# Head of a fused attention kernel: weight splits on other engines, first loads from two queues, V projection behind Q's

### What is the reference?

```python
# 16 batches; x (512 x 512), ctx (120 x 512); 8 heads of 16
Qh, Kh, Vh = heads(x @ W_q), heads(ctx @ W_k), heads(ctx @ W_v)
attn = softmax(Qh @ Kh.T / sqrt(16))
X    = x + concat(attn @ Vh) @ W_o
h    = relu(X @ w1.T + b1)
Y    = h @ w2.T + b2 + X
out  = Y + softmax(Y @ ctx.T) @ ctx
```

### Which lines change?

ScalarE makes the high parts of wo, w1 and w2, after its work on q and v of batch 0. GpSimd makes the low parts of w1 (ahead of x's) and of w2 (in four chunks); VectorE keeps the low part of wo alone. wq and batch 0's x are issued from ScalarE's queue, the other loads from SyncE's, with wv and what follows it behind a wait for x's third chunk, and w1 ahead of batch 1's x. The V projection of batch 0 comes behind Q's and uses the bank `late[0]`; the first rank matmuls no longer wait for v, the first products with v do.

```diff
 SyncE
-            sp.dma_start(wk[:, :, :], wk_d).then_inc(kv_weights_loaded, 16)
+            sp.dma_start(wk[:, :, :], wk_d).then_inc(wk_loaded, 16)
             load_early_keysT(0)
-            sp.dma_start(wv[:, :, :], wv_d).then_inc(kv_weights_loaded, 16)
-            sp.dma_start(wq[:, :, :], wq_d).then_inc(wq_loaded, 16)
-            for c in range(CHUNKS):
-                sp.dma_start(xT[0][:, c, :], xT_d[0, :, c, :]).then_inc(first_x_loaded[c], 16)
             sp.dma_start(pair_rows[:, :], pair_rows_d).then_inc(masks_loaded, 16)
             sp.dma_start(max_rows[:, :], max_rows_d).then_inc(masks_loaded, 16)
+            sp.wait_ge(first_x_loaded[CHUNKS - 2], 16)
+            sp.dma_start(wv[:, :, :], wv_d).then_inc(wv_loaded, 16)
...
             sp.dma_start(b2[:, :], b2_d).then_inc(small_loaded, 16)
+            sp.dma_start(w1T[:, :, :], w1T_d).then_inc(w1_loaded, 16)
             load_x(1, 1)
-            sp.dma_start(w1T[:, :, :], w1T_d).then_inc(ffn_loaded, 16)
+            sp.dma_start(w2T[:, :, :], w2T_d).then_inc(w2_loaded, 16)
             sp.wait_ge(v_mm, 1)
             load_early_keysT(1)
             load_late_keysT(0)
-            sp.dma_start(w2T[:, :, :], w2T_d).then_inc(ffn_loaded, 16)
 GpSimd
             build_k(0)
+            pool.wait_ge(w1_split, 1)
+            nc.gpsimd.tensor_tensor(w1T_lo[:, :, :], w1T[:, :, :], w1T_hi[:, :, :].bitcast(fp32), SUB).then_inc(w1_split, 1)
...
                     split_x(a + 1, p)
                 if not has_late:
-                    pool.wait_ge(ffn_loaded, 32)
-                    nc.gpsimd.tensor_copy(w2T_hi[:, :, :], w2T[:, :, :]).then_inc(w2_split, 1)
                     pool.wait_ge(w2_split, 1)
-                    nc.gpsimd.tensor_tensor(w2T_lo[:, :, :], w2T[:, :, :], w2T_hi[:, :, :].bitcast(fp32), SUB).then_inc(w2_split, 1)
-                    pool.wait_ge(w2_split, 2)
+                    for c in range(CHUNKS):
+                        nc.gpsimd.tensor_tensor(w2T_lo[:, c, :], w2T[:, c, :], w2T_hi[:, c, :].bitcast(fp32), SUB).then_inc(w2_split, 1)
+                    pool.wait_ge(w2_split, 1 + CHUNKS)
 ScalarE
+            act.dma_start(wq[:, :, :], wq_d).then_inc(wq_loaded, 16)
+            for c in range(CHUNKS):
+                act.dma_start(xT[0][:, c, :], xT_d[0, :, c, :]).then_inc(first_x_loaded[c], 16)
             act.wait_ge(wq_loaded, 16)
...
             round_k(0)
+            stack_q(0)
             copy_v(0, first_batch=True)
-            stack_q(0)
+            act.wait_ge(small_loaded, 16 * 4)
+            nc.scalar.copy(wo_hi[:, :], wo[:, :]).then_inc(wo_split, 1)
+            act.wait_ge(w1_loaded, 16)
+            nc.scalar.copy(w1T_hi[:, :, :], w1T[:, :, :]).then_inc(w1_split, 1)
+            act.wait_ge(w2_loaded, 16)
+            nc.scalar.copy(w2T_hi[:, :, :], w2T[:, :, :]).then_inc(w2_split, 1)
 VectorE
             def split_wo():
-                dve.wait_ge(small_loaded, 16 * 4)
-                nc.vector.tensor_copy(wo_hi[:, :], wo[:, :]).then_inc(wo_split, 1)
                 dve.wait_ge(wo_split, 1)
                 nc.vector.tensor_tensor(wo_lo[:, :], wo[:, :], wo_hi[:, :].bitcast(fp32), SUB).then_inc(wo_split, 1)
-                def split_w1():
-                    dve.wait_ge(ffn_loaded, 32)
-                    nc.vector.tensor_copy(w1T_hi[:, :, :], w1T[:, :, :]).then_inc(w1_split, 1)
-                    dve.wait_ge(w1_split, 1)
-                    nc.vector.tensor_tensor(w1T_lo[:, :, :], w1T[:, :, :], w1T_hi[:, :, :].bitcast(fp32), SUB).then_inc(w1_split, 1)
...
                     split_wo()
-                    split_w1()
                 merge_heads()
 TensorE
-            pe.wait_ge(kv_weights_loaded, 32)
+            pe.wait_ge(wk_loaded, 16)
             project_k(0, first_batch=True)
-            project_v(0, first_batch=True)
             pe.wait_ge(wq_split, 2)
             project_q(0, range(CHUNKS), first_batch=True)
+            project_v(0, first_batch=True)
...
-                        pe.wait_ge(v_copied, a + 1)
+                        if has_late:
+                            pe.wait_ge(v_copied, a + 1)
...
                 def weigh_values(odd):
+                    if not has_late:
+                        pe.wait_ge(v_copied, 1)
...
-                        pe.wait_ge(w2_split, 2)
+                        pe.wait_ge(w2_split, 1 + CHUNKS)
```

More of the change, by code:

```diff
@@ L132, in cross_attention_ffn_attention @@
         masks_loaded = sem("masks_loaded")
-        kv_weights_loaded = sem("kv_weights_loaded")
+        wk_loaded = sem("wk_loaded")
+        wv_loaded = sem("wv_loaded")
         wq_loaded = sem("wq_loaded")
         small_loaded = sem("small_loaded")
-        ffn_loaded = sem("ffn_loaded")
+        w1_loaded = sem("w1_loaded")
+        w2_loaded = sem("w2_loaded")
         first_x_loaded = [sem(f"first_x_loaded{c}") for c in range(CHUNKS)]
@@ L349, in copy_v @@
                     act.wait_ge(pv_mm, 2 * n)
-                halves = early[0][0:KEYS, 0:PROJ].rearrange("k (pair odd d) -> k pair odd d", odd=2, d=HEAD_DIM)
+                halves = (late[0] if first_batch else early[0])[0:KEYS, 0:PROJ].rearrange("k (pair odd d) -> k pair odd d", odd=2, d=HEAD_DIM)
                 pairs = v_ones[:, :, :].rearrange("k (pair odd) c -> k pair odd c", odd=2)
@@ L382, in relu @@
                     act.wait_ge(up_mm, CHUNKS * b + c + 1)
-                    if first and c == 0:
-                        act.wait_ge(small_loaded, 16 * 4)
                     if c >= 2 or not first:
@@ L708, in project_v @@
             def project_v(n, first_batch=False):
-                if not first_batch:
+                if first_batch:
+                    pe.wait_ge(wv_loaded, 16)
+                else:
                     pe.wait_ge(x1_done, CHUNKS * (n - 1) + 1)
                 for c in range(CHUNKS):
-                    last = nc.tensor.matmul(early[0][0:KEYS, 0:PROJ], early_keysT[:, c, :], wv[:, c, :],
+                    last = nc.tensor.matmul((late[0] if first_batch else early[0])[0:KEYS, 0:PROJ], early_keysT[:, c, :], wv[:, c, :],
                                             start=c == 0, stop=c == CHUNKS - 1)
                 last.then_inc(v_mm, 1)
-            pe.wait_ge(kv_weights_loaded, 32)
+            pe.wait_ge(wk_loaded, 16)
             project_k(0, first_batch=True)
-            project_v(0, first_batch=True)
             pe.wait_ge(wq_split, 2)
             project_q(0, range(CHUNKS), first_batch=True)
+            project_v(0, first_batch=True)
             def step(pair, p, has_late=True, has_early=True, first=False, has_next=True):
```

### What did one profiled run look like?

One profiled execution on the slowest core, in us unless ns is written; L12 is line 12 of the kernel. 1 busy time (PEld: TensorE's weight loads), 2 busy tenths in 40 slices (PEclk: granted clock), 3 DMA queues, 4 the chain that ended last, 5 costly groups with the idle time before them and its releaser, 6 DMA issues.

```text
span 729.7 us, 10819 instructions
## 1 busy us (share of the span) xinstructions
PE 697.9 (96%) x3708; PEld 565.2 (77%) x3708; DVE 545.0 (75%) x833; ACT 368.9 (51%) x759; POOL 213.3 (29%) x135
## 2 busy tenths in 40 slices
PE   4569999999999999999999999999999999999996
PEld 4347787878878787887878788787878878787786
DVE  4986887767788777778877777887777788774823
ACT  4436365654636565463656546365654636565321
POOL 1631333332133333213333331333323133330200
PEclk9579999999999999999999999999999999999998
DMA  8110040310404021040402203040220404020011
GB/s 309 50 31 42 14 143 1 89 69 14 142 13 142 0 88 67 13 142 13 142 0 90 66 13 142 10 145 0 85 71 13 142 8 148 1 84 2 28 45 57
DMA packets 20835, 48.83 MB, mean 67 GB/s; under 512 B 2768, under 2 KB 8016, under 8 KB 18640
## 3 DMA queue, kind: packets, MB, share of 16 engines
q1 hardware_dynamic: 20816, 48.58, 19.9%
HBM read 31.79 MB, written 16.78 MB: 67 GB/s over the span
## 4 chain that ended last, share of the span: by engine, by line
PE 92%; DVE 4%; issue 1%; ACT 1%; DMA 1%; POOL 0%; SPq 0%; DVEq 0%; POOLq 0%
PE late L683 17%; PE late L684 17%; PE late L685 17%; PE late L840 8%; PE early L762 4%; PE early L743 4%; PE early L683 3%; PE early L685 3%; PE early L684 3%; PE odds L683 2%; PE odds L685 2%; PE odds L684 2%; PE evens L770 2%; PE odds L770 2%; PE evens L705 2%; PE early L712 2%
## 5 line engine op out<-in xcount | busy, mean ns | idle before, releaser
L331 POOL TENSOR_TENSOR x1T_lo<-x1T,x1T_hi 128x512 fp32r<-128x512 f32 x64 | 82.8, 1324 | 203.9 <-ACT x1T_hi L427 203.9
L310 POOL TENSOR_TENSOR xT_lo<-xT,xT_hi 128x2048 fp32r<-128x2048 f32 x15 | 69.2, 4612 | 233.3 <-DVE xT_hi L504 233.3
L683 PE MATMUL late<-x1T_hi,w1T_hi 128*128 128x512 f32 x256 | 103.3, 404 | 0.4 <-POOL x1T_lo L331 0.3
L684 PE MATMUL late<-x1T_lo,w1T_hi 128*128 128x512 f32 x256 | 101.6, 397 | 0.0
L685 PE MATMUL late<-x1T_hi,w1T_lo 128*128 128x512 f32 x256 | 101.3, 396 | 0.0
L526 DVE TENSOR_TENSOR hT_lo<-hT,hT_hi 128x512 fp32r<-128x512 f32 x64 | 44.0, 687 | 75.0 <-ACT hT_hi L388 75.0
L683 PE MATMUL late<-hT_hi,w2T_hi 128*128 128x512 f32 (+1 forms) x248 | 98.7, 398 | 0.0
L685 PE MATMUL late<-hT_hi,w2T_lo 128*128 128x512 f32 (+1 forms) x248 | 97.2, 392 | 0.0
L684 PE MATMUL late<-hT_lo,w2T_hi 128*128 128x512 f32 (+1 forms) x248 | 96.9, 391 | 0.0
L387 ACT ACTIVATE hT<-late,b 128x512 f32<-128x512 f32 x64 | 44.0, 688 | 95.7 <-PE late L685 95.3
L522 DVE TENSOR_REDUCE neg_max<-early 128x4 f32<-128x480 f32 x128 | 75.1, 650 | 2.7 <-PE early L743 2.2
(11 more groups left out here) (135 smaller groups left out, 1399.9 us busy)
## 6 DMA issues: line engine op xcount, KB each, us to landing
outT_dram<-outT SPq DMA_DIRECT2D x64, 256.0 KB, 2.2
xT<-xT_dram SPq DMA_DIRECT2D x15, 1024.0 KB, 6.5
early_keysT<-ctxT_dram SPq DMA_DIRECT2D x16, 240.0 KB, 3.1
late_keysT<-ctxT_dram SPq DMA_DIRECT2D x16, 240.0 KB, 2.5
keys<-ctx_dram SPq DMA_DIRECT2D x16, 240.0 KB, 3.5
xT<-xT_dram SPq DMA_DIRECT2D x4, 256.0 KB, 6.5
x2T<-w1T_dram SPq DMA_DIRECT2D x1, 1024.0 KB, 8.5
outT<-w2T_dram SPq DMA_DIRECT2D x1, 1024.0 KB, 11.6
```

Source lines behind the costliest of these rows:

```text
L310: nc.gpsimd.tensor_tensor(xT_lo[:, :, :], xT[p][:, :, :], xT_hi[:, :, :].bitcast(fp32), SUB).then_inc(x_split, 1)
L331: nc.gpsimd.tensor_tensor(x1T_lo[:, c, :], x1T[:, c, :], x1T_hi[:, c, :].bitcast(fp32), SUB).then_inc(x1_split, 1)
L683: nc.tensor.matmul(out, w_hi, m_hi, start=first and n == 0, stop=False)
L684: nc.tensor.matmul(out, w_hi, m_lo, start=False, stop=False)
```

### How long did it take before?

| | |
|---|---|
| time, median of 3 runs | 730.28 us |
| span of the profiled execution | 729.7 us |
| TensorE matmul busy | 697.9 us (96%) |
| VectorE busy | 545.0 us (75%) |
| ScalarE busy | 368.9 us (51%) |
| GpSimd busy | 213.3 us (29%) |
| TensorE busy, 20 to 32 us | 9.24 of 12.00 us |
| TensorE busy, 32 to 41 us | 0.28 of 9.00 us |
| VectorE busy, 20 to 41 us | 20.92 of 21.00 us |
| TensorE busy, 58 to 70 us | 12.00 of 12.00 us |

### What did the forecast say?

VectorE was taken to limit the head, TensorE the rest from about 58 us. Gains of 6.8 + 1 = 7.8 us less 2.0 us of costs gave 5.8 us: 730.3 - 5.8 = 724.5 us, range 720.5 to 728.0.

### What happened to the run time?

Change in run time: -1.0%.

The changed kernel took 722.23 us (median of 4 runs, 720.78 to 723.21) against 729.0 us before (727.6 to 731.0): ratio 0.9896, 95% interval 0.9869 to 0.9923, so about 1% or 7 us faster. The spans of the two profiled executions are 729.7 and 721.2 us, 8.5 us apart. Slow executions are left out of all the ratios: one of the kernel with only GpSimd's split of w2 moved took 782.0 us, at a mean granted clock of 0.84, and one of the kernel before took 1399.44 us.

The account below looks back on a forecast made before the run.

Parts of the forecast that it names:

- The wait that it named: Head, before the merge: VectorE's splits of wo and w1 delay it from 32.77 to 39.58 us, 6.8 us of pure waiting.
- VectorE beside GpSimd's longer train: Head, about 21 to 36 us: wo_lo and the merge's first operations stretch beside GpSimd's splits, a cost of 1.5 us.
- Earlier loads: Start of the head: earlier issue of wq and x brings the Q projection about 1 us forward.
- the prediction allowed 0.5 us: Head, ScalarE: some 6 us of added roundings in an idle stretch of 5.65 us, up to 0.5 us late.
- its slower case: Head: VectorE queues behind GpSimd, w2's late landing holds ScalarE; merge near 42 us, 733 us; chance of slower 0.05.
- The new wait ahead of wv: Loads in the head: the wait leaves the DMA queues empty for a moment, a cost given no size.
- Saved in the head reaches the end nearly whole: From about 58 us TensorE sets the pace, so the head's saving should reach the end nearly whole.

### Why was the prediction right, and where it was not?

The prediction was 724.5 us, from 720.5 to 728.0; measured were 722.23 us. It said that VectorE's splits of wo and w1 kept the merge of the heads waiting, and that the change would take that away for 5.8 us in all; between the medians of all runs it was 6.8 us (729.0 to 722.23), between the two profiled executions 8.5. The wait that it named was there and is gone; what made the splits so long it saw only in part. That the sum came so close is in part luck: 1.5 us of cost did not come, 1 us of gain from the loads did not reach the merge, and 1.6 us behind the merge, in these two executions, stood nowhere in it.

*The main cause: the merge no longer waits for VectorE.* It began at 32.67 us in place of 39.58, 6.9 us sooner, and the 8.5 us from there to x1 stayed. Before, the products with v that its first operation reads were done at 32.28 us and it waited 7.3 us for VectorE; the prediction counted 6.8 us, from even_numer's end at 32.77, but only the merge's second operation reads that. After, these products were done at 32.59 us and the merge began 0.08 us later. With the moved splits alone and all loads as before the kernel took 0.9912 of the time (0.9877 to 0.9947; merge at 32.92 us), with the new loads and the V projection alone 0.9973 (0.9954 to 0.9991; merge at 36.76). The whole change gave 0.9896. So the splits carry most of it. Alone the loads give about 2 us; what they add to the moved splits is not shown, as the merge came only 0.25 us earlier with both and the intervals of the two times overlap.

*What the splits' train was made of: read too simply.* The prediction counted w1's 2.91 and 6.47 us as time the split "took", and saw GpSimd's hand only in wo_lo's 4.92 us. Most of those times was standing: when only GpSimd's split of w2 was moved out of the way, w1's two parts took 1.22 and 2.29 us on the same engine, the merge began at 33.15 us, and the kernel took 0.9936 of the time (0.9912 to 0.9959). So the 20.3 us from the maxima to the merge held some 6 us in which VectorE stood behind GpSimd's split of w2. wo_lo's standing, 4.92 us for 0.68, came on top of that and stayed in that kernel (4.91). Taking w1 off VectorE and taking w2's split off its side were two ways to the same gain.

*VectorE beside GpSimd's longer train, put at 1.5 us on wo_lo and the merge: it cost nothing there.* wo_lo took 0.68 us, having begun before GpSimd's next subtraction (which then took 4.93 us, not 4.60). The first operation of the merge took 0.75 us and the two reciprocals 3.53, while GpSimd was at w2_lo; before, with GpSimd idle, they took 0.74 and 3.52. What was stretched was the rounding of batch 1's x, 4.08 us for 1.22. GpSimd's subtraction behind it waited 1.16 us for it, the merge did not. The Trainium skill, page "SBUF — State Buffer", section "Who interferes with whom", has the rule: VectorE's copies in their two-port mode contend with GpSimd, and its instructions with two SBUF inputs with a GpSimd instruction that reads SBUF; whoever issued first holds the ports for its whole instruction; an instruction with at most one SBUF input, outside the two-port modes, does not contend. The traces agree: the merge reads one input from PSUM, the reciprocal has one input; w1_lo has two from SBUF, and before it ended 2.15 us after GpSimd's w2_lo did (39.66 against 37.51).

*Earlier loads, put at 1 us: twice that at the start, nothing at the merge.* The first Q matmul came at 8.39 us for 10.34, the maxima 1.97 us earlier. But even_numer ended at 32.52 us for 32.77, only 0.25 us earlier, and the products with v that the merge waits for were done 0.31 us later. 1.3 us went to ScalarE standing before w2's rounding (w2 landed at 22.5 us; the maxima, transposed at 23.14, were copied at 24.45), where the prediction allowed 0.5 us and put it down to ScalarE's work; w2's late landing stood only in its slower case. The work itself was over-counted: the three roundings took 4.4 us (0.63 + 1.91 + 1.90), not some 6. With w2's load issued ahead of batch 1's x the stand was gone and the copy followed 0.03 us after the transposes. Another 1.0 us went to TensorE's clock: the products with v ran at a granted clock of 0.50 (its lower level, 1.2 GHz) until about 32 us and took 3.33 us from first to last, while before it had risen to 1.00 (2.4 GHz) by 31 and they took 2.32.

*The new wait ahead of wv, named as a cost and put at nothing: none shows.* The DMA engines' busy share from 5 to 10 us was 0.61 for 0.95, but w2 landed at 22.5 us, and at 23.0 with the splits moved and the old loads.

*"Saved in the head reaches the end nearly whole": right.* The 6.9 us at the merge were all there at the second batch's rank step, its first products of k_stack and q_stack (50.25 for 57.12). The profiled execution gained 1.6 us more after it: before, TensorE's granted clock was 0.72 from 57 to 63 us and w1's passes came every 0.43 us, in the changed kernel 1.00 and 0.23 us. The prediction did not have this term. It isn't established as a gain of the change: runs of one kernel differ by 2.4 us (the 4 of the changed kernel) to 4.5 us (19 of the kernel before).

### What carries over to other kernels?

A long time of a VectorE instruction need not be the price of its work: compare it with the same form elsewhere in the trace (128x2048 copy: 1.22 us alone, 2.91 and 4.08 beside GpSimd), and look at which GpSimd instruction ended just before it did. Before moving work off VectorE, ask whether moving the GpSimd instruction beside it does the same; here moving GpSimd's split of w2 alone gave 0.6% of the 1.0% (0.9936, 0.9912 to 0.9959). And a rounding that waits for a load does not belong in front of a critical copy in a fixed program order: the load can go earlier, as tried here (the copy then came 0.03 us after its input, not 1.3; the time, 720.93 us for 722.23, does not tell the two apart), or the rounding later, which was not tried.

### What was not expected of the hardware?

TensorE's granted clock fell to its lower level (0.50, 1.2 GHz; 1.00 is 2.4 GHz) in the head of each kernel, and not in the same places: in the kernel before it stood at 0.50 from 18 to 30 us, from 35 to 44 and from 59 to 61, in the changed kernel from 19 to 32. Time of the stretch, busy time (PE, PEld, DVE, ACT, POOL) and granted clock of the changed kernel by stretch:

```profile
25.00:32.00 7.00, 6.50 (x24) 2.76 (x24) 1.52 (x2) 6.13 (x12) 5.92 (x2) 0.50 0.00 0
32.00:38.00 6.00, 3.62 (x20) 2.18 (x12) 5.18 (x6) 0.52 (x1) 4.00 (x4) 0.99 0.01 3
38.00:46.00 8.00, 5.79 (x33) 5.07 (x34) 5.10 (x12) 4.58 (x13) 3.29 (x3) 1.00 0.00 1
46.00:50.00 4.00, 2.34 (x8) 0.97 (x6) 3.87 (x7) 3.86 (x6) 3.52 (x4) 1.00 0.93 313
50.00:56.00 6.00, 5.75 (x33) 5.04 (x34) 5.32 (x10) 2.91 (x5) 0.19 (x1) 1.00 0.02 8
```

Of the kernel before, around the same step:

```profile
52.00:57.00 5.00, 3.25 (x12) 1.72 (x10) 4.33 (x8) 4.83 (x10) 4.51 (x5) 1.00 0.72 259
57.00:63.00 6.00, 5.88 (x25) 4.93 (x26) 3.76 (x8) 1.85 (x4) 0.07 (x1) 0.72 0.00 0
```

In the changed kernel it stayed up from 33 us through all of these stretches, though TensorE was busy only 2.34 of 4.00 us from 46 to 50. In the kernel before it was busy 3.25 of 5.00 us from 52 to 57, and the clock fell just after. Of the seven kernels profiled, three show a fall in the second batch's rank step or just behind it (the kernel before, the one with only the new loads and V, the one with only GpSimd's split of w2 moved) and one a fall late in the span (the changed kernel with w2's load ahead of batch 1's x, 0.66 from 680 to 685 us): those four take 672.2 to 672.6 us from that step to the end. The three with neither take 670.0 to 671.0 us. So such a stretch goes with 1.2 to 2.6 us here. In the kernel before with 32 matmuls that nobody reads put into TensorE's gap, the clock stayed up in the gap and at 57 to 63 us but fell at 46 us, under wo's matmuls, after TensorE had stood 2.95 us; the kernel was no faster (1.0011, 0.9993 to 1.0029). In the changed kernel TensorE stood as long, 2.96 us, before wo's matmuls, and the clock stayed up. What decides where it falls was not settled.
